# Ordering the preparation anew: token rows in halves on VectorE, and only the first 256 tokens rounded before item 0

## The edit

GpSimd no longer writes the normalised token rows `x1`; VectorE does, in two halves of 512 tokens, and each half is transposed into banks that turn with the weight slabs. ScalarE copies the transposed rows to SBUF (`xT`). Ahead of item 0 only the first 256 tokens are scaled and rounded; the other 768 are done in items 2, 4 and 9 to 12. The two halves of the context get banks and power results of their own. The splits of the context's keys go to GpSimd. The order of the slabs changes, the copies of the context's values go out as 8 transfers where there were 16, and slab 15 and the first slab of the output weights are split inside item 0.

```diff
-SLABS = ((K_CK, 0), (K_CK, 1), (K_CV, 1), (K_CV, 0), (K_Q, 0), (K_V, 0), (K_K, 0), (K_QX, 0),
-         (K_Q, 1), (K_QX, 1), (K_Q, 2), (K_QX, 2), (K_K, 1), (K_Q, 3), (K_QX, 3), (K_V, 1))
+SLABS = ((K_CK, 0), (K_CK, 1), (K_Q, 0), (K_K, 0), (K_QX, 0), (K_CV, 1), (K_CV, 0), (K_V, 0),
+         (K_Q, 1), (K_QX, 1), (K_K, 1), (K_Q, 2), (K_QX, 2), (K_Q, 3), (K_QX, 3), (K_V, 1))
+TOKENS = NW, NW + 1
+BANKS = (0, 1, 2, TOKENS[0], 3, 4, 8, 9, 10, 11, TOKENS[1], 12, 13, 14)
+QUANT_ITEMS = {2: (1, 0), 4: (1, 1), 9: (2, 0), 10: (2, 1), 11: (3, 0), 12: (3, 1)}
...
 # TensorE, preparation
+            weight_product(2)
...
             context_keys(0)
+            ln_transposes(0)
+            context_keys(1)
+            weight_product(3)
             weight_product(4)
+            context_transposes(0)
+            context_transposes(1)
...
             context_values(0)
-            context_transposes(0)
-            weight_product(6)
-            context_keys(1)
+            weight_product(8)
             context_values(1)
-            weight_product(7)
-            context_transposes(1)
-            ln_transposes(1)
-            ln_transposes(0)
-            weight_product(8)
             weight_product(9)
...
-            pe.wait_ge(s["y1_done"], 8)
-            for kind, n in ((0, 4), (1, 7), (2, 6)):
+            pe.wait_ge(s["quant"], 2)
+            pe.wait_ge(s["vx_lo"], 2)
+            for kind, n in ((0, 2), (2, 3), (1, 4)):
...
             weight_product(11)
+            ln_transposes(1)
             weight_product(12)
+            transpose_heads(0, 0, 2, 4)
+            transpose_heads(0, 2, 2, 4, 5)
+            transpose_heads(0, 8, 1, 1, 4)
             weight_product(13)
             weight_product(14)
...
             project(1, (0, 2, 1, 3), fresh=True)
-            transpose_heads(0, 0, 2, 4)
-            transpose_heads(0, 2, 2, 4, 3)
-            transpose_heads(0, 8, 1, 1, 4)
 # ScalarE
-                copy(y1[n % 4], ps[:, 4 + 2 * c:6 + 2 * c, :]..., scale=..., bias=...).then_inc(s["y1_done"], 1)
+            def inputs_out(b, c):
+                act.wait_ge(s["ln_out"], 2 * (b // 2) + c + 1)
+                wait(act, "quant", 2 * b + c - 1)
+                for k in range(4):
+                    last = copy(yb[:, c, k, :], xT[:, c, b * S:(b + 1) * S], scale=..., bias=...)
...
 # ScalarE, in item(i)
                 softmax(i, 1)
+                if i == 0:
+                    act.wait_ge(s["ld_vx"], 16 * 8)
+                    proj_split(0)
...
                 prob_out(i, 0)
+                if i == 0:
+                    straight_heads(15)
                 if project_next:
                     copy_v(i + 2, par)
+                if i in QUANT_ITEMS:
+                    inputs_out(*QUANT_ITEMS[i])
 # VectorE
+            def token_rows(h):
+                dve.wait_ge(s["rs_done"], h + 1)
+                for n in range(4):
+                    t = 4 * h + n
+                    V.tensor_scalar(x1[h][:, n, :], x_sb[:, t * H:(t + 1) * H], mv[:, t, 0:1], rs8[:, t:t + 1], ALU.subtract, ALU.mult)
 # VectorE, in item(i)
                 maxima(i, 1)
+                if first:
+                    normalise(1, 1)
...
+                if i in QUANT_ITEMS:
+                    clip(*QUANT_ITEMS[i])
...
+                if i in QUANT_ITEMS:
+                    nearest(*QUANT_ITEMS[i])
                 cross_tail(i)
+                if i in QUANT_ITEMS:
+                    lower(*QUANT_ITEMS[i])
 # GpSimd
-            for n in range(NT):
-                PL.tensor_scalar(x1[:, n * H:(n + 1) * H], x_sb[:, n * H:(n + 1) * H], mv[:, n, 0:1], rs8[:, n:n + 1],
-                                 ALU.subtract, ALU.mult).then_inc(s["x1_done"], 1)
```

More of the change, by code:

```diff
@@ L102, in build @@
         late = sb("late", [P, 4096], F32)
+        yb = sb("yb", [P, C, 4, S], BF16)
         bn = sb("bn", [P, NT, 6], F32)
@@ L119, in build @@
         rstd = sb("rstd", [P, 2 * LNB], F32)
-        kx_sum, kx_ve, kx_rs = (sb(name, [P, G], F32) for name in ("kx_sum", "kx_ve", "kx_rs"))
+        kx_sum, kx_ve, kx_rs = (sb(name, [P, 2 * G], F32) for name in ("kx_sum", "kx_ve", "kx_rs"))
         negmax = sb("negmax", [P, 8], F32)
@@ L130, in build @@
         vslo = plo[:, 0:2048].rearrange("p (m n) -> p m n", m=2)
-        kxn = xq[:, 2:4, :, :].rearrange("p a c n -> p (a c n)").bitcast(F32)
-        x1 = xn[:, :, :].rearrange("p a b -> p (a b)")[:, 0:NT * H]
+        kxn = plo[:, 2048:6144].bitcast(F32)
+        x1 = [xn[:, h, 0:4 * H].rearrange("p (n d) -> p n d", n=4) for h in range(2)]
+        xT = stage[:, :].rearrange("p (c n) -> p c n", c=C)
         at = [0]
@@ L151, in build @@
         vuse = sb("vuse", [P, 2, 2, D], F32)
-        y1 = [flat_sq[:, 0:512].bitcast(BF16), flat_sq[:, 512:1024].bitcast(BF16), qklo[:, 0:1024],
-              vraw[:, :, :, :].rearrange("p a t d -> p (a t d)").bitcast(BF16)]
-        h1 = [v.bitcast(F16) for v in y1]
+        hb16 = yb[:, :, :, :].bitcast(F16)
         mhi = xq[:, 0, :, :]
@@ L235, in wait, with turn @@
                 eng.wait_ge(s[name] if isinstance(name, str) else name, v)
-        turned = [n for n in range(NW) if SLABS[n][0] not in STRAIGHT]
+        turned = [n for n in BANKS if n < NW]
         def unit(n, c):
             return 2 * turned.index(n) + c
+        def turn(n, c):
+            return 2 * BANKS.index(n) + c
         def w_dest(w, n, c):
@@ L323, in _ @@
             tokens(0)
-            slab(2)
-            slab(3)
+            for n in range(2, 5):
+                slab(n)
             tokens(1)
             sp.dma_start(wr_sb[:, :].rearrange("p (c e) -> p c e", c=C), wr.rearrange("(c p) e -> p c e", p=P)).then_inc(s["ld_tables"], 16)
-            for n in range(4, 12):
+            for n in range(5, 15):
                 slab(n)
@@ L334, in _ @@
             sp.wait_ge(s["vx_lo"], 2)
-            for b in range(B):
-                rows = slice(SC * (b % 2), SC * (b % 2) + SC)
+            for r in range(2):
                 for h in range(2):
[L338 to L341, removed]
+                    to, rows = slice(SC * h, SC * h + SC), slice(SC * r, SC * r + SC)
+                    for o, i in ((vxhi, vshi), (vxlo, vslo)):
+                        sp.dma_start(o[to, :].rearrange("p (m r n) -> p m r n", m=2, r=2)[:, :, r, :], i[rows, :, :]).then_inc(s["ld_vx"], 16)
+            for n in range(15, NW + NP):
                 slab(n)
@@ L386, in split3, with bank_free, ln_transposes @@
                 return mm(o, alo, bhi, False, stop)
-            def ln_transposes(c):
-                pe.wait_ge(s["x1_done"], NT)
-                pe.wait_ge(s["vx_lo" if c else "kx_aff"], 2)
-                for n in range(NT):
-                    last = nc.tensor.transpose(bank(4 + 2 * c + n // 4, P, (n % 4) * P), x1[:, n * H + c * P:n * H + (c + 1) * P], ident)
-                last.then_inc(s["lnT_ps"], 1)
+            def bank_free(v):
+                if v >= 0:
+                    n, c = BANKS[v // 2], v % 2
+                    if n < NW:
+                        pe.wait_ge(s["wlo_done"], unit(n, c) + 1)
+                    else:
+                        pe.wait_ge(s["ln_out"], 2 * (n - NW) + c + 1)
+            def ln_transposes(h):
+                pe.wait_ge(s["x1_done"], 4 * h + 4)
+                for c in range(C):
+                    v = turn(TOKENS[h], c)
+                    bank_free(v - 4)
+                    for n in range(4):
+                        last = nc.tensor.transpose(bank(v % 4, P, n * P), x1[h][:, n, c * P:(c + 1) * P], ident)
+                    last.then_inc(s["lnT_ps"], 1)
             def weight_product(n):
@@ L400, in weight_product @@
                 for c in range(C):
-                    u = unit(n, c)
-                    wait(pe, "wlo_done", u - 3)
+                    v = turn(n, c)
+                    bank_free(v - 4)
                     for k in range(4):
-                        last = mm(bank(u % 4, P, k * P), ring[:, n % RING, k * H + c * P:k * H + (c + 1) * P], centre, True, True)
+                        last = mm(bank(v % 4, P, k * P), ring[:, n % RING, k * H + c * P:k * H + (c + 1) * P], centre, True, True)
                     last.then_inc(s["wps"], 1)
@@ L409, in context_products, with context_keys @@
                 for c in range(C):
-                    last = split3(bank(4 + n), chi[:, c, m * P:(m + 1) * P], clo[:, c, m * P:(m + 1) * P],
+                    last = split3(bank(4 + 2 * m + n % 2), chi[:, c, m * P:(m + 1) * P], clo[:, c, m * P:(m + 1) * P],
                                   kvhi[:, c, n * 512:(n + 1) * 512], kvlo[:, c, n * 512:(n + 1) * 512], c == 0, c == C - 1)
                 return last
+            def context_keys(m):
+                context_products(m, 0)
+                context_products(m, 1).then_inc(s["kv_ps"], 1)
             def context_values(m):
[L415 to L419, removed]
+                pe.wait_ge(s["kx_aff"], m + 1)
                 context_products(m, 2)
```

(172 more changed lines are left out.)

38 lines of the change are left out of this document (16 added, 22 removed).

## The computation

```python
# x: (4, 256, 256); ctx: (4, 64, 256); 16 query heads of 128, 8 key/value groups
h = _ln(_layernorm(x), ln_w, ln_b)
lin = lambda w, w_s, in_s: einsum('bsi,oi->bso', _div_clamp_fp8(h, in_s) * in_s, w) * w_s
q, qx, k = _ln(lin(wq..)), _ln(lin(wqx..)), _ln(lin(wk..))     # layernorm over each head
v = lin(wv..)
kx, vx = split(einsum('bsi,oi->bso', ctx, w_kv_x)); kx = _ln(kx)
cat = concatenate([_gqa(q, k, v), _gqa(qx, kx, vx)])
x = x + tanh(g_xattn) * (_div_clamp_fp8(cat, smooth) @ wproj.T) * scales
x = x + tanh(g_ffn) * _ffn(_layernorm(x))                      # 8 experts, top 2, and a shared one
```

## Where the time went without the edit

| | |
|---|---|
| median of three runs | 548.48 us |
| profiled execution, its own time | 548.76 us |
| its span | 547.0 us |
| mean granted TensorE clock | 0.963 |
| TensorE busy | 489.9 us (90%) |
| VectorE busy | 432.4 us (79%) |
| ScalarE busy | 384.9 us (70%) |
| GpSimd busy | 322.1 us (59%) |

### One profiled run, no edit

The page is one execution under the profiler, slowest core; times in us unless marked ns, Lnnn a source line. Parts: engine busy times, 40 slices in busy tenths (PEclk is TensorE's granted clock), DMA queues, the critical chain, the costliest instruction groups (busy, mean ns, idle before and its releaser), DMA issues.

```text
span 547.0 us, 12469 instructions
## 1 busy us (share of the span) xinstructions
PE 489.9 (90%) x4285; PEld 392.0 (72%) x4285; DVE 432.4 (79%) x967; ACT 384.9 (70%) x1066; POOL 322.1 (59%) x367
## 2 busy tenths in 40 slices
PE   5683975899999999999999999999999885789986
PEld 4362863788888888888888888888887752566755
DVE  3551956799999888888888999989999978586634
ACT  3552945898889777877788788878888764476641
POOL 0725016688777756676667667765777510787740
PEclk9786896999999999999999999999999999799999
DMA  8727351211121000000000000000111321454225
GB/s 265 215 60 194 84 187 33 78 46 41 40 66 53 1 2 1 2 2 1 3 2 1 1 3 1 2 1 2 40 40 37 120 78 40 106 170 96 87 79 181
DMA packets 16576, 33.61 MB, mean 61 GB/s; under 512 B 2973, under 2 KB 9633, under 8 KB 16514
## 3 DMA queue, kind: packets, MB, share of 16 engines
q1 hardware_dynamic: 14306, 27.69, 16.9%
q0 software_dynamic: 2208, 5.12, 3.3%
HBM read 25.46 MB, written 6.16 MB: 58 GB/s over the span
## 4 chain that ended last, share of the span: by engine, by line
PE 79%; DVE 9%; ACT 5%; POOL 3%; issue 2%; DMA 1%; DVEq 0%; SPq 0%; ACTq 0%; POOLq 0%
PE ps L381 62%; PE ps L480 6%; PE ps L531 5%; PE ps L537 2%; POOL xn L1711 2%; PE ps L734 2%; POOL rstd L1716 1%; DVE wlo L1140 1%; PE ps L715 1%; ACT q L779 1%; DVE xn L1214 1%; DMA ring<-in_wall 1%; DVE late L1449 1%; DVE var L1205 1%; DVE bn L1097 0%
## 5 line engine op out<-in xcount | busy, mean ns | idle before, releaser
L1731 POOL TENSOR_SCALAR late<-late,rinv 128x256 f32<-128x256 f32 x128 | 72.1, 575 | 73.9 <-DVE rinv L1246 73.9
L381 PE MATMUL ps<-whi,xq 128*128 128x128 f16 (+1 forms) x512 | 93.3, 249 | 5.9 <-DVE xn L1217 3.1
L381 PE MATMUL ps<-wlo,xq 128*128 128x128 bf16 (+1 forms) x512 | 89.8, 249 | 0.0
L1722 POOL TENSOR_TENSOR qklo<-q,late 128x512 bf16<-128x512 f32 x64 | 74.1, 1158 | 25.0 <-DVE late L1226 25.0
L904 ACT ACTIVATE late<-ps,negmax 128x256 f32<-128x256 f32 x128 | 59.5, 470 | 30.9 <-DVE negmax L1238 30.9
L1716 POOL TENSOR_TENSOR rstd<-var,mhalf 128x10 f32<-128x10 f32 x32 | 63.0, 1970 | 22.0 <-DVE var L1209 22.0
L779 ACT ACTIVATE q<-ps,aff 128x512 f32<-128x512 f32 (+2 forms) x98 | 71.2, 729 | 6.6 <-PE ps L436 5.2
L381 PE MATMUL ps<-late,vuse 128*128 128x256 f32 x256 | 67.8, 392 | 0.8 <-ACT late L779 0.8
L381 PE MATMUL ps<-phi,catq 128*128 128x256 f16 x256 | 57.7, 273 | 1.2 <-DVE catq L1280 1.2
L381 PEld LDWEIGHTS ps<-whi,xq 128*128 128x128 f16 x512 | 50.7, 99 | 10.4 <-issue 3.5
L381 PE MATMUL ps<-plo,catq 128*128 128x256 bf16 x256 | 57.6, 273 | 0.0
(11 more groups left out here) (211 smaller groups left out, 1339.3 us busy)
## 6 DMA issues: line engine op xcount, KB each, us to landing
ring<-in_wall SPq DMA_DIRECT2D x16, 512.0 KB, 3.8
ring<-in_ffn SPq DMA_DIRECT2D x11, 512.0 KB, 3.6
ring<-in_wp SPq DMA_DIRECT2D x8, 512.0 KB, 4.3
ring<-sums SPq DMA_DIRECT2D x8, 256.0 KB, 4.7
rows<-stage SPq DMA_DIRECT2D x2, 768.0 KB
x_sb<-in_x SPq DMA_DIRECT2D x2, 512.0 KB, 8.2
vxhi<-phi SPq DMA_DIRECT2D x8, 128.0 KB, 2.4
vxlo<-plo SPq DMA_DIRECT2D x8, 128.0 KB, 2.5
```

The source lines that it names most:

```text
L381: return nc.tensor.matmul(o, lhsT, rhs, start=start, stop=stop, **k)
L1722: PL.tensor_tensor(qklo[:, cols], q32[:, cols], qk[:, cols], ALU.subtract).then_inc(s["qlo_done"], 1)
L1731: last = PL.tensor_scalar(prob[:, cols], prob[:, cols], rinv[:, n:n + 1], 1.0, ALU.mult, ALU.mult)
```

## On the chip

Run time went up by 5.6%.

The changed kernel takes 576.97 us (median of four runs, 572.25 to 579.12) against 545.97 us (542.74 to 548.61) for the kernel before on the same chips: a ratio of 1.056, with a 95% interval of 1.046 to 1.066. It is about 31 us slower. The profiled execution took 577.02 us, its span is 575.2 us against 547.0 us, and the mean granted TensorE clock is 0.940 against 0.963.

What follows compares the result with a forecast made beforehand. Up to item 0 a chain across engines (GpSimd's tiles, TensorE's transposes, ScalarE's copies) was taken to bound the kernel, from item 1 TensorE; -11 + 2 + 2 = -7 us gave 541.5 us, range 535 to 547.5.

Steps and rivals of the forecast that it cites:

- The preparation: Ahead of item 0: GpSimd's 9.6 us and 7.5 us of copies leave the chain, 6 us lost, so 11 us sooner.
- The two gross savings: Ahead of item 0: 9.6 us of GpSimd's token tiles and about 7.5 of 10 us of ScalarE's scaled copies, 17 us.
- The work moved into item 0: In item 0: ScalarE's splits of slab 15 (2.9 us) and the first output-weight slab feed the chain, +2 us.
- The rounding in six items: Later copies and VectorE passes: items 9 to 12 take theirs nearly free, items 2 and 4 overflow, +2 us.
- The sentence for the other side: ScalarE and VectorE overflow in six rounding items and item 0, some 2 us each, 14 us: 551.5 us; slower given 0.08.

## Afterwards

### Why the prediction was wrong

The forecast was 541.5 us, within 535 to 547.5, and most likely faster. The kernel takes 577 us and is 5.6% slower. Three terms made the sum.

**The preparation: right in kind and size.** It said that taking GpSimd's row of eight token tiles (9.6 us) and three quarters of the scaled copies off the chain ahead of item 0, less about 6 us given back, would bring the items forward by 11 us. They came 9.65 us sooner, by the power that GpSimd raises once in each item (90.84 against 100.49 us in item 0). The two gross savings came to 17 us, so about 7 were lost again. That they went where the forecast put its 6 us, into the weight tails and the context steps, is not shown; one wait that it did not name stands there too, and is told at the end of this section. VectorE writes the same eight tiles in 2.8 us in all:

```profile
L1113 DVE TENSOR_SCALAR xn<-x_sb,mv,rs 128x256 f32<-128x256 f32 x8 | 2.8, 408 | 0.0
```

**The work moved into item 0: right in kind, too small.** It gave +2 us for slab 15 and the first slab of the output weights; item 0 took 16.19 us instead of 11.00, so +5.2. TensorE stood 2.4 us for ScalarE's copy of the probabilities and 1.0 us for GpSimd's tails of the queries, both behind the splits, and its clock fell to 0.51 behind them. With the two slabs put back ahead of item 0 (in a kernel that also had the rounding moved behind what TensorE waits for) item 0 took 11.00 us.

**The rounding in six items: the step that failed.** It gave +2 us, since TensorE was as full around 120 us with VectorE at 12.07 of 13 us as around 200 us with VectorE at 11.25, so that items 9 to 12 "should take theirs nearly free". They cost 4.6 to 5.95 us each, and the six items 32.2 us together. This is the main cause of the slower kernel. The reasoning counted busy time on engines that had time left; what decides is what stands behind the new work in the same engine's list. Here VectorE waited 2.90 us at its clip for ScalarE's four copies, with the accumulation behind it that frees the PSUM bank of TensorE's next product (the values times the probabilities), and ScalarE's own copy of the second head's probabilities, which the second half of that product needs, stood behind the four copies. TensorE stopped for 3.02 us in each of the six items, 18.1 us in all. With VectorE's passes moved one item later and the four copies moved behind the copy of the probabilities, and nothing left out, the kernel took 550.06 us instead of 577, and the six stops were gone.

**The clock was not in the sum at all.** Behind five of the six stops TensorE's granted clock was at 1.2 instead of 2.4 GHz for a time, and the 42 products that take 5.12 us at full clock took 6.8 to 8.1. That is about 13 us of the 32.2. When moving VectorE's passes alone cut the stops to 1.8 us, the clock stayed full in the rounding items and the rounding cost fell by half, to 16.3 us.

**The copies were also larger than estimated.** Four copies of 256 columns were put at 1.6 us; they took 2.06 us, 594 ns each in the items. The Trainium skill, page "ScalarE: Activation LUTs", section "What ACT_TABLE_LOAD costs", gives an activation with a bias from memory about 280 ns plus 0.833 ns for each element, 93 ns more for each further such operand, and an overlap of 93 ns for neighbours. By an estimate from that page a copy with scale and bias from memory takes 587 ns, and four take 2.07 us; the trace agrees, with 594 ns and 2.06 us. The fixed part is paid four times, so that 1,024 columns cost 2.06 us where the kernel before paid 1,214 ns for them in one instruction.

**The sentence for the other side** named the right items and far too small a price: it gave each of the rounding items and item 0 about 2 us by overflow, 551.5 us in all. Overflow is worth at most 5.2 us in the rounding items, the part that stayed when the order was repaired; VectorE was then busy 60.06 of 65 us. The rest was a wait that a busy share doesn't show, and the clock behind it.

So the change as a whole was a gain of 9.65 us that was paid back more than three times. With the rounding moved behind what TensorE waits for and the two slabs back ahead of item 0 the kernel takes 544.25 us against 547.08, and the ratio, 0.998 (0.995 to 1.002), shows no difference clear of the noise: of the remaining gain of 8.8 us at item 0 the rounding spends 5.2.

One thing was only read in the trace and not tried. Ahead of item 0, ScalarE takes the squares of item 0 only once it has split the router's weights, and that waits for tables whose transfers are queued behind slab 14. ScalarE stood idle for 8.22 us there:

```profile
43.86 4.65 PE ps L387 x48
...
49.86 3.15 DMA lane_sb<-in_lanes
...
53.04 0.21 ACT wrhi L791
53.25 0.91 ACT sq L879
```

The first projection is among the 48 products that end at 48.5 us, and its squares start at 53.25. TensorE was busy 1.47 of the 10 us from 50 to 60. How much of this the end would see is open.

### What to carry to other kernels

When work is added to a pipelined loop, idle time of the engine is not yet room: look at what stands behind the new instruction in the same list, and above all put no instruction that waits for another engine ahead of one that frees a buffer. A wait that the profile puts down to "issue" should be checked against the instructions that end just before it, here 0.09 us. And price a stop of TensorE with what the clock does after it: behind five of six stops of 3.02 us another 1.6 to 3.0 us were lost.

### What the hardware showed that was not expected

TensorE's clock: of the six stops of 3.02 us five were followed by a stretch at 1.2 GHz and one (item 4) was not. Single stops of 1.8 and of 0.8 us on average left it at 1.00. Short stops near each other did not: in item 0 of the kernel after, stops of 1.6, 2.4 and 1.0 us with 1.75 and 1.13 us of work between them were followed by 0.51 from 97 to 99 us. The Trainium skill, page "TensorE: Matmul & The Clock Gate", section "Part 1: The HAM clock gate (the "warmup" mystery)", says that the clock depends on how busy the engine has been recently; the trace agrees, with the group of 42 products at 8.1 us behind a stop and 5.12 without.

VectorE and GpSimd slow each other. VectorE's last rounding pass took 0.41 us in the items of the kernel after, where GpSimd stood idle beside it, and 1.37 us an item later, where a subtraction of GpSimd ran beside it. The first fence is the kernel after, the second the kernel with VectorE's passes and ScalarE's copies moved:

```profile
225.86 0.57 POOL L1749 TENSOR_SCALAR vuse<-vraw 128x256 f32<-128x256 f32 x1
226.96 0.41 DVE L1163 TENSOR_SCALAR xq<-yb 128x1024 f16<-128x1024 f16 x1
```

```profile
223.48 1.16 POOL L1747 TENSOR_TENSOR qklo<-q,late 128x512 bf16<-128x512 f32 x1
223.55 1.37 DVE L1164 TENSOR_SCALAR xq<-yb 128x1024 f16<-128x1024 f16 x1
```

The pass ends 0.28 us after GpSimd's subtraction does, as if it had waited for it. In item 3 of the same kernel the two start together, and it is the subtraction that takes longer, 1.43 us:

```profile
133.56 1.43 POOL L1747 TENSOR_TENSOR qklo<-q,late 128x512 bf16<-128x512 f32 x1
133.56 0.41 DVE L1164 TENSOR_SCALAR xq<-yb 128x1024 f16<-128x1024 f16 x1
```

The Trainium skill, page "SBUF — State Buffer", section "SBUF: two separate sides", says that VectorE and GpSimd share a pair of ports under an exclusive lock, so that for certain operations the later one waits for the whole of the earlier; the trace agrees, with 1.37 against 0.41 us for the pass and 1.43 against 1.16 us for the subtraction. The 0.96 us between the two passes is close to the 1.02 us by which items 10 to 12 of that kernel exceed 11.03. The four items with the slow pass, 10 to 13, hold 3.8 of the 5.2 us that remained. Items 3 and 5, which have passes but no copies of their own, point the same way: with only VectorE's passes moved the pass took 1.39 us there and the items 11.91 us, and with the copies moved too 0.41 or 0.42 us and 10.89 us. No run changed this alone, so it is likely and not shown.
